# Score stacks of attention filled with rows of zeros to 64 rows

## Chip, cores and metric

One Trainium2 chip, one of its cores. The metric is the device time of one launch in microseconds, the median of several runs; the launch computes two layers of a small model.

## What is computed

The reference takes x of 4 x 1024 tokens of 256 channels. Layer 0 is a layer norm, causal attention with 16 heads of 16 channels, times silu of a mixture of 8 experts; layer 1 is a linear recurrence times silu of a feed-forward network. The change concerns the scores of the first attention:

```
q = jnp.einsum('bld,dhe->blhe', x, Wq)
k = jnp.einsum('bld,dhe->blhe', x, Wk)
v = jnp.einsum('bld,dhe->blhe', x, Wv)
a = jnp.einsum('bqhd,bkhd->bhqk', q, k) / Dh ** 0.5
a = jnp.where(mask, a, NEG_INF)
a = jax.nn.softmax(a, axis=-1)
o = jnp.einsum('bhqk,bkhd->bqhd', a, v)
```

## The kernel before

The program has four stages, one after the other: `build_project` (norm, queries, keys, values, routing), `build_attend` (attention of layer 0), `build_experts`, `build_finish`. Their queues and orders are written out by hand, and engines wait for each other by semaphores.

**Split operands.** Queries and keys are each held as two parts, high and low, in DRAM (`g.qk_parts`). A score is the sum of three products (`TERMS`, L48: high-high, high-low, low-high). They are made in one matmul by stacking the three along the contraction: 3 x 16 = 48 rows (`STACK`, L51). `qst` and `kst` (L688, L689) hold the stacks of four heads, a "quad": two heads side by side in the free dimension (`PAIRS`), two on the two halves of the 128 partitions (`GROUP = 64`, L633). Of the 64 rows of a half, 48 hold terms and two more (`MAXROWS`) hold, on the query side, the negated row maximum in two parts, and ones on the key side. `rows_of(h, count)` (L750) gives the rows of a head: it starts at partition 0 or 64 and has `count` rows.

**Units.** A unit is one batch row and one quad, 16 in all. In a unit PE does three kinds of matmul:

- row matmuls (`row_tile`, L880, matmul L890), 48 of them: scores with queries on the partitions, 48 rows. DVE takes the row maxima from them (L1007 with the causal mask, L1011 without);
- turned matmuls (`slot`, L930), 48 of them in 12 steps: scores with keys on the partitions, 50 rows, so that the maximum is already subtracted. ACT takes the exponential (L975) into `probs`;
- value matmuls (`values`, L909): `vst` of 17 columns (16 of the values and a column of ones) times `probs`, for four heads onto four groups of output partitions, into `outps`; ACT copies it out (L969).

The row matmuls of a unit run one or two units ahead of its turned matmuls, interleaved with those of the unit before (`tiles_beside`). After DVE's last maximum of a unit, PE turns the maxima (L897), ACT copies them to `maxturned` (L957) after the 38th of the 48 turned items, and SP writes them with four small DMAs into the rows behind the terms (`max_rows`, L783 to L789).

**The start of the stage.** SP issues the loads of all four quads of the first batch row (`load`, L776: for each quad 12 transfers of 128 KB through `load_term`, L769, and one of 272 KB for `vst`, L780), then `max_rows(0, 0)`, then two loads of 1 MB for the experts (L822). The keys of the first quad are issued by ACT instead (L986), followed by the 16 small rows of ones (L993). POOL sends 20 groups of tokens to the experts' queues (L835). PE's first row matmul waits for the first quad's 13 transfers (`stack_in`, L883), and the first turned matmul for the four DMAs with the maxima (`max_in`, L923). In the rest of the stage a quad's loads are issued when its buffers are free, three units ahead of their use.

In the last batch row POOL sends the other tokens, and ACT and POOL split the first expert's weights between units (L984, L862). The last unit's row matmuls end about a unit and a quarter before the stage does.

Of the kernel before, what the change touches and what calls it, by code (L numbers as in the profile page):

```python
# [17 lines left out]
F32 = mybir.dt.float32  # L18
# [10 lines left out]
B, L, D = 4, 1024, 256  # L29
H, DH = 16, 16  # L30
# [5 lines left out]
QUADS = H // 4  # L36
QT = L // P
PARTS = 2
VW = DH + 1
E, F = 8, 1024  # L40
FC = F // P
TOPK = 2
CAP = int(1.25 * N / E)
# [5 lines left out]
WCOLS = KC * F  # L49
MATS = 3  # L50
STACK = len(TERMS) * DH  # L51
MAXROWS = PARTS


# [2 lines left out]
PRIME = 16  # L57
# [575 lines left out]
GROUP = 64  # L633
PAIRS = 2
# [36 lines left out]
def build_attend(nc, g, wg, wu):  # L671
# [3 lines left out]
    with ExitStack() as ctx:  # L675
# [51 lines left out]
        LOADS = 2 * 2 * len(TERMS) + 1  # L727
# [22 lines left out]
        def rows_of(h, count):  # L750

            return slice(GROUP * (h % 2), GROUP * (h % 2) + count), h // 2

        def slots(eng, slot):
# [7 lines left out]
            for k in range(TAIL, QUADS * NS + TAIL):  # L762
                slot(B - 1, k)

        def load_term(eng, i, q, side, n):

            st, part = (qst, kst)[side], TERMS[n][side]
            for a in range(2):
                eng.dma_start(st[q][GROUP * a + n * DH:GROUP * a + (n + 1) * DH, :, :].bitcast(F32),  # L769
                              g.qk_parts[side, part, 4 * DH * q:4 * DH * (q + 1), bass.ds(i * L, L)].rearrange(  # L770
                                  "(h a d) t -> a d h t", a=2, d=DH)[a]).then_inc(stack_in[q], 16)

        with nc.Block() as block:
            @block.sync
            def _(sp):
                def load(i, q, keys=True):  # L776
                    for n in range(len(TERMS)):
                        for side in range(1 + keys):
                            load_term(sp, i, q, side, n)
                    sp.dma_start(vst[q][:, :, :], g.v_rows[bass.ds(i * QUADS + q, 1), :, :, :].rearrange(  # L780
                        "o p t c -> p (o t) c")).then_inc(stack_in[q], 16)

                def max_rows(u, q):  # L783
                    sp.wait_ge(max_copied, PRIME + u + 1)
                    for r in range(MAXROWS):
                        for a in range(2):
                            row, first = GROUP * a + STACK + r, (2 * r + a) * PAIRS * QT
                            sp.dma_start(qst[q][row:row + 1, :, :].rearrange("o h t -> o (h t)").bitcast(F32),
                                         maxturned[first:first + PAIRS * QT, :].bitcast(F32)).then_inc(max_in[q], 16)  # L789

                def slot(i, k):
                    unit, s = k // NS, k % NS
                    u = i * QUADS + unit
                    if s == LOAD_NEXT and exists(i, unit - 1) and exists(i, unit + 3):
                        sp.wait_ge(scoreT_done, PRIME + u * 4 * NS)
                        sp.wait_ge(pv_done, PRIME + u * NS)
                        load(i + (unit + 3) // QUADS, (unit + 3) % QUADS)
                    if s in KEEP_OUT:
                        qc = KEEP_OUT[s]
                        if exists(i, unit - qc):  # L800
                            done = unit - qc
                            sp.wait_ge(out_copied, PRIME + (i * QUADS + done) * 2 + qc + 1)
                            row, q = i + done // QUADS, done % QUADS
                            tokens = bass.ds(row * L + qc * BANK, BANK)
                            for h in range(4):
                                head = 4 * q + h
                                sp.dma_start(g.attn_t[head * DH:(head + 1) * DH, tokens],
                                             outT[qc][32 * h:32 * h + DH, :]).then_inc(out_kept[qc], 16)
                                sp.dma_start(g.weight_sums[head:head + 1, tokens],
                                             outT[qc][32 * h + DH:32 * h + VW, :]).then_inc(out_kept[qc], 16)  # L810
                    if s == TURN_MAX and exists(i, unit + 1):
                        max_rows(u + 1, (unit + 1) % QUADS)
                    if isinstance(i, int) and i == B - 1 and k == QUADS * NS - 1:
                        sp.wait_ge(sent, 16 * NT * TOPK)
                        sp.wait_ge(max_done, PRIME + B * QUADS * NTILE)
                        sp.dma_start(g.queue[:, :, :], g.queues[0:CAP, :].rearrange("(t p) d -> p t d", p=P)).then_inc(first_queue_in, 16)

                for q in range(QUADS):
                    load(0, q, keys=q > 0)
                max_rows(0, 0)  # L820
                for m, w in enumerate((wg, wu)):
                    sp.dma_start(g.raw(m).rearrange("p (c f) -> p c f", c=KC),  # L822
                                 w[0].rearrange("(c p) f -> p c f", p=P)).then_inc(expert_in[m], 16)
                slots(sp, slot)
                sp.wait_ge(first_queue_in, 16)
# [53 lines left out]
            def _(pe):  # L879
                def row_tile(row, u, q, t):  # L880
                    h, qt, half = TILES[t]
                    if t == 0:
                        pe.wait_ge(stack_in[q], PRIME + 16 * LOADS * (row + 1))  # L883
                    pe.wait_ge(max_done, PRIME + u * NTILE + t - NSCORE + 1)
                    k0 = half * BANK
                    width = min(BANK, (qt + 1) * P - k0)
                    bank = score[t % NSCORE]
                    wide = max(width, NARROW)
                    part, pair = rows_of(h, STACK)
                    nc.tensor.matmul(bank[:, 0:wide], qst[q][part, pair, qt * P:(qt + 1) * P],  # L890
                                     kst[q][part, pair, k0:k0 + wide], start=True, stop=True).then_inc(score_done, 1)

# [21 lines left out]
                def slot(i, k):  # L914
                    unit, s = k // NS, k % NS
                    u, q, row = i * QUADS + unit, unit % QUADS, i + unit // QUADS
                    qc, j = STEPS[s]
                    off = max(0, (j - qc * TPC) * P)
                    ahead, tiles = tiles_beside(s)
                    tiles = list(tiles) if exists(i, unit + ahead) else []  # L920
                    ahead += unit
                    if s == 0 and exists(i, unit):
                        pe.wait_ge(max_in[q], PRIME + 32 * MAXROWS * (row + 1))  # L923
                    for n, h in enumerate(TURNED_HEADS):
                        m = 4 * s + n
                        if exists(i, unit):
                            free_place(pe, u * ITEMS + m + (m > TURN_AT) - NTURNED)
                            low = min(off, BANK - NARROW)
                            part, pair = rows_of(h, STACK + MAXROWS)
                            nc.tensor.matmul(place(u, m)[:, low:BANK], kst[q][part, pair, j * P:(j + 1) * P],  # L930
                                             qst[q][part, pair, qc * BANK + low:(qc + 1) * BANK],
                                             start=True, stop=True).then_inc(scoreT_done, 1)
                        if tiles:
                            row_tile(i + ahead // QUADS, i * QUADS + ahead, ahead % QUADS, tiles.pop(0))
                        if m == TURN_AT and exists(i, unit + 1):
                            turn_max(u + 1)
                        if n == 2 and s >= LAG and exists(i, unit):
                            values(u, q, s - LAG)
                        if n == 2 and s < LAG and exists(i, unit - 1):
                            values(u - 1, (unit - 1) % QUADS, NS + s - LAG)  # L940
                    assert not tiles
# [12 lines left out]
            def _(act):  # L954
# [4 lines left out]
                def slot(i, k):  # L959
# [20 lines left out]
                    if isinstance(i, int) and i == B - 1 and k in PIECE_AT:  # L980
# [2 lines left out]
                        act.wait_ge(expert_in[m], 16)  # L983
                        nc.scalar.copy(g.parts(m)[0][:, cols], g.raw(m)[:, cols]).then_inc(expert_hi, 1)  # L984

                for n in range(len(TERMS)):  # L986
                    load_term(act, 0, 0, 1, n)
                act.wait_ge(ones_set, PRIME + 2)
                for q in range(QUADS):
                    for a in range(2):  # L990
                        for r in range(MAXROWS):
                            row = GROUP * a + STACK + r
                            act.dma_start(kst[q][row:row + 1, :, :].rearrange("o h t -> o (h t)").bitcast(F32), ones).then_inc(ones_in, 16)  # L993
                copy_max(0)
                slots(act, slot)
# [1004 lines left out]
```

## Time and profile before

| | us |
|---|---|
| median of 3 runs | 1401.4 |
| lowest and highest | 1386.77, 1414.65 |
| the profiled execution | 1399.74 |
| its span | 1398.0 |
| PE busy in it | 1235.2 |
| DVE busy | 989.3 |
| ACT busy | 687.6 |
| POOL busy | 314.1 |

The profile gives for each engine its busy time, and for stretches of the span the granted clock of PE: 1.00 stands for 2.4 GHz, 0.50 for 1.2 GHz, and values between are a mean over both. PEld is PE's loading of weights. DMA share is the mean busy share of the 16 DMA engines. A matmul's form names the weights as rows * columns ("50*128" is 50 rows, 128 columns) and then the moving operand. "DMA" as releaser of a wait means that the data of a transfer was awaited.

### The profile page before, as it was taken

The numbers are of one execution on the slowest core, as the hardware profiler recorded it, in microseconds if no ns is written. First come the engines' busy times: TensorE is split into PE (matmuls) and PEld (weight loads), VectorE is DVE, ScalarE is ACT, GpSimd is POOL, SyncE is SP. The second block draws the span as 40 slices with busy tenths as digits, with TensorE's granted clock in tenths as the row PEclk, the third lists the DMA queues.
The fourth block names the chain that finished last, engine by engine and source line by source line (L and its number), as shares of the span: only waits on it lengthen the run. The fifth ranks groups of instructions, "written<-read, shape, count | busy, mean of one in ns | idle before, by whom it ended". The sixth has DMA issues, their size and how long they took to land. (4 is left out here: it accounts for less than half of the span.)

```text
span 1398.0 us, 22827 instructions
## 1 busy us (share of the span) xinstructions
PE 1235.2 (88%) x8011; PEld 905.6 (65%) x8011; DVE 989.3 (71%) x2494; ACT 687.6 (49%) x1430; POOL 314.1 (22%) x351
## 2 busy tenths in 40 slices
PE   6787458999999999999799999999986679999998
PEld 6666334333333333333299999999976668888887
DVE  7699757999989999782056565555662468888873
ACT  3333103778877877766444445454533323333332
POOL 0022150121112112675000000000041434444110
PEclk9999855999999999876589999999998799999999
DMA  8079795446535644411136234442332512222100
GB/s 297 16 207 228 174 190 124 64 68 95 87 65 80 95 77 71 87 47 48 48 127 207 90 104 162 170 160 74 126 128 64 155 32 61 65 69 70 39 16 31
DMA packets 100596, 144.01 MB, mean 103 GB/s; under 512 B 29749, under 2 KB 65527, under 8 KB 100481
## 3 DMA queue, kind: packets, MB, share of 16 engines
q1 hardware_dynamic: 93536, 127.98, 36.5%
q0 software_dynamic: 6144, 13.65, 3.8%
q10 hardware_dynamic: 800, 0.92, 0.5%
q8 instruction: 64, 1.05, 0.3%
q14 instruction: 52, 0.42, 0.1%
HBM read 92.68 MB, written 52.30 MB: 104 GB/s over the span
## 5 line engine op out<-in xcount | busy, mean ns | idle before, releaser
L975 ACT ACTIVATE probs<-scoreT 128x512 f32<-128x512 f32 (+3 forms) x768 | 328.7, 495 | 127.8 <-PE scoreT L930 118.8
L890 PE MATMUL score<-kst,qst 48*128 48x512 f32 (+2 forms) x768 | 268.3, 440 | 25.7 <-DMA vst<-v_rows 24.0
L930 PEld LDWEIGHTS scoreT<-qst,kst 50*128 50x128 f32 x768 | 134.7, 202 | 234.9 <-ACT probs L975 210.8
L930 PE MATMUL scoreT<-qst,kst 50*128 50x512 f32 (+2 forms) x768 | 258.6, 439 | 23.8 <-ACT probs L975 20.9
L1007 DVE CUSTOM_DVE_ANT_0 score<-score,queue 128x128 f32<-128x128 f32 (+3 forms) x512 | 241.3, 508 | 45.8 <-PE score L890 44.0
L1011 DVE TENSOR_REDUCE rowmax<-score 128x1 f32<-128x512 f32 x256 | 172.7, 685 | 18.5 <-PE score L890 17.1
L909 PE MATMUL outps<-probs,vst 128*17 128x512 f32 (+3 forms) x1536 | 181.4, 548 | 4.1 <-POOL probs L855 1.5
L890 PEld LDWEIGHTS score<-kst,qst 48*128 48x128 f32 x768 | 136.4, 202 | 38.8 <-DMA vst<-v_rows 24.5
L855 POOL TENSOR_SCALAR_AFFINE_SELECT probs<-probs 128x512 f32<-128x512 f32 x128 | 81.5, 637 | 345.3 <-ACT probs L975 345.1
L1400 DVE TENSOR_TENSOR hlo<-hidden,hhi 128x320 fp32r<-128x320 f32 x128 | 80.9, 632 | 76.3 <-ACT hhi L1341 76.3
L1341 ACT CAST hhi<-hidden 128x320 fp32r<-128x320 f32 x128 | 58.9, 460 | 133.8 <-DVE hidden L1396 133.8
L1396 DVE TENSOR_TENSOR hidden<-act_out,ups 128x320 f32<-128x320 f32 x128 | 62.1, 485 | 56.3 <-ACT act_out L1337 34.6
L104 PE MATMUL yps<-split,fhhi 128*128 128x256 f32 x224 | 65.8, 294 | 21.6 <-DVE fhlo L1807 19.3
L1239 POOL TENSOR_TENSOR state<-state,shares 128x1024 f32<-128x1024 f32 x8 | 19.4, 2421 | 288.4 <-DMA shares<-shares_t 288.4
L1752 ACT CAST fhhi<-fhidden 128x512 fp32r<-128x512 f32 x48 | 29.8, 621 | 86.6 <-DVE fhidden L1884 86.6
L1007 DVE DVE_READ_ACCUMULATOR2_ANT rowmax<- 128x1 f32 x512 | 71.4, 139 | 0.0
L1609 POOL DMA_INDIRECT answer<-answers,index x64 | 65.0, 1016 | 23.5 <-issue 17.1
L835 POOL DMA_INDIRECT queues<-xn_all,slots x64 | 63.0, 985 | 15.8 <-issue 15.3
L105 PE MATMUL yps<-split,fhlo 128*128 128x256 f32 x224 | 65.1, 290 | 0.0
L106 PE MATMUL yps<-split,fhhi 128*128 128x256 f32 x224 | 64.9, 290 | 0.0
L1386 DVE TENSOR_TENSOR qlo<-tps,qhi 128x256 fp32r<-128x256 f32 x40 | 16.1, 417 | 63.6 <-ACT qhi L1329 63.6
L909 PEld LDWEIGHTS outps<-probs,vst 128*17 128x17 f32 x1536 | 27.1, 97 | 50.5 <-issue 26.8
(271 smaller groups left out, 3130.7 us busy)
## 6 DMA issues: line engine op xcount, KB each, us to landing
qk_parts<-parts SPq DMA_DIRECT2D x32, 512.0 KB, 3.9
qst<-qk_parts SPq DMA_DIRECT2D x96, 128.0 KB, 6.1
kst<-qk_parts SPq DMA_DIRECT2D x90, 128.0 KB, 7.0
fresh<-in_L_ffn_wg SPq DMA_DIRECT2D x8, 1024.0 KB, 7.4
fresh<-in_L_ffn_wu SPq DMA_DIRECT2D x8, 1024.0 KB, 9.5
raw<-in_L_ffn_wd SPq DMA_DIRECT2D x8, 1024.0 KB, 11.7
state<-attn_t SPq DMA_DIRECT2D x14, 512.0 KB, 4.2
queues<-zeros SPq DMA_DIRECT2D x10, 512.0 KB, 6.4
```

Of the source, the lines that this page charges most:

```text
L104: nc.tensor.matmul(out, left[0], right[0], start=first, stop=False)
L105: nc.tensor.matmul(out, left[1], right[0], start=False, stop=False)
L106: return nc.tensor.matmul(out, left[0], right[1], start=False, stop=last)
L855: nc.gpsimd.affine_select(out=tile, in_=tile, compare_op=ALU.is_ge, fill=0.0, base=0, pattern=[[0, 4], [1, P]], channel_multiplier=-1).the ...
L890: nc.tensor.matmul(bank[:, 0:wide], qst[q][part, pair, qt * P:(qt + 1) * P], kst[q][part, pair, k0:k0 + wide], start=True, stop=True).then ...
L909: mm = nc.tensor.matmul(outps[32 * h:32 * h + VW, off:BANK], vst[q][:, j, h * VW:(h + 1) * VW], probs[s % 3][:, h, off:BANK], start=j == 0 ...
L930: nc.tensor.matmul(place(u, m)[:, low:BANK], kst[q][part, pair, j * P:(j + 1) * P], qst[q][part, pair, qc * BANK + low:(qc + 1) * BANK], s ...
L975: nc.scalar.activation(probs[s % 3][:, h, off:BANK], place(u, m)[:, off:BANK], ACT.Exp).then_inc(exp_done, 1)
L1007: nc.vector.tensor_tensor_reduce(out=bank, in0=bank, in1=causal[:, BANK - width:BANK], scale=1.0, scalar=-3e38, op0=ALU.add, op1=ALU.max, ...
L1011: nc.vector.tensor_reduce(top, bank, AX.X, ALU.max).then_inc(max_done, 1)
L1400: nc.vector.tensor_tensor(hlo[:, f, cols], hidden[n % 2][:, :], hhi[:, f, cols].bitcast(F32), ALU.subtract).then_inc(hlo_done, 1)
L1609: nc.gpsimd.indirect_dma_start(answer[k][s][:, t, :], None, g.answers, bass.IndirectOffsetOnAxis(ap=index[s][:, k, t:t + 1], axis=0)).then ...
```

## The change

Each half of `qst` and `kst` now begins with 14 rows of zeros (`IDLE = 64 - STACK - PARTS`), the terms follow in rows 14 to 61, the maxima and the ones in rows 62 and 63. The row matmuls use 62 rows, the turned ones 64. The zeros come from rows of `g.answers` that `build_project` has cleared (L265 of before), by 16 new transfers of 14 rows of 8 KB, once at the start of the stage. The first gate of `row_tile` counts four more transfers for each quad.

```
+IDLE = 64 - STACK - PARTS

+        def idle_rows(eng, stack, q):
+            for a in range(2):
+                eng.dma_start(stack[GROUP * a:GROUP * a + IDLE, :, :].rearrange("p h t -> p (h t)").bitcast(F32),
+                              g.answers[E * CAP:E * CAP + IDLE * PAIRS * L // D, :].rearrange(
+                                  "(p c) d -> p (c d)", p=IDLE)).then_inc(stack_in[q], 16)
...
-                eng.dma_start(st[q][GROUP * a + n * DH:GROUP * a + (n + 1) * DH, :, :].bitcast(F32),
+                eng.dma_start(st[q][GROUP * a + IDLE + n * DH:GROUP * a + IDLE + (n + 1) * DH, :, :].bitcast(F32),
...
-                            row, first = GROUP * a + STACK + r, (2 * r + a) * PAIRS * QT
+                            row, first = GROUP * a + IDLE + STACK + r, (2 * r + a) * PAIRS * QT
...
                 for q in range(QUADS):
+                    idle_rows(sp, qst[q], q)
                     load(0, q, keys=q > 0)
...
-                        pe.wait_ge(stack_in[q], PRIME + 16 * LOADS * (row + 1))
+                        pe.wait_ge(stack_in[q], PRIME + 16 * (LOADS * (row + 1) + 4))
...
-                    part, pair = rows_of(h, STACK)
+                    part, pair = rows_of(h, IDLE + STACK)
...
-                            part, pair = rows_of(h, STACK + MAXROWS)
+                            part, pair = rows_of(h, IDLE + STACK + MAXROWS)
...
+                idle_rows(act, kst[0], 0)
                 for n in range(len(TERMS)):
                     load_term(act, 0, 0, 1, n)
+                for q in range(1, QUADS):
+                    idle_rows(act, kst[q], q)
                 act.wait_ge(ones_set, PRIME + 2)
...
-                            row = GROUP * a + STACK + r
+                            row = GROUP * a + IDLE + STACK + r
```

SP's queue at the start of the stage, before: the queries of the first quad, its values, then the queries and keys of the second.

```order
L769 DMA qst<-qk_parts 16x2x1024 x6
L780 DMA vst<-v_rows 128x544
L769 DMA qst<-qk_parts 16x2x1024 x2
L769 DMA kst<-qk_parts 16x2x1024 x2
L769 DMA qst<-qk_parts 16x2x1024 x2
```

The same place after the change (`answers` is the source of the zeros; L777 is what was L769, L788 what was L780):

```order
L769 DMA qst<-answers 14x2048 x2
L777 DMA qst<-qk_parts 16x2x1024 x6
L788 DMA vst<-v_rows 128x544
L769 DMA qst<-answers 14x2048 x2
L777 DMA qst<-qk_parts 16x2x1024 x2
L777 DMA kst<-qk_parts 16x2x1024 x2
```

A pair of transfers now stands ahead of each quad's loads, so all eight stand ahead of the first row of maxima.

ACT's queue at the start of the stage, before: its last copy of the stage before, the first quad's keys, the rows of ones, the first cast of maxima.

```order
L435 COPY vrow<-vps 128x64x16
L246 UNCONDITIONAL_BRANCH
L953 UNCONDITIONAL_BRANCH
L769 DMA kst<-qk_parts 16x2x1024 x6
L993 DMA kst<-queue 1x16x128 x16
L957 CAST maxturned<-scoreT 64x128
```

The same place after the change (L1005 is what was L993, L966 what was L957):

```order
L436 COPY vrow<-vps 128x64x16
L247 UNCONDITIONAL_BRANCH
L962 UNCONDITIONAL_BRANCH
L769 DMA kst<-answers 14x2048 x2
L777 DMA kst<-qk_parts 16x2x1024 x6
L769 DMA kst<-answers 14x2048 x6
L1005 DMA kst<-queue 1x16x128 x16
L966 CAST maxturned<-scoreT 64x128
```

Two transfers of zeros stand ahead of the first quad's keys, and six between them and the ones. PE's, DVE's and POOL's orders are as before.

## Rows read from the trace of the kernel before

**Rows 1.** The page: busy time, and granted clock and bytes in 40 slices.

```profile
PE 1235.2 (88%) x8011; PEld 905.6 (65%) x8011; DVE 989.3 (71%) x2494; ACT 687.6 (49%) x1430; POOL 314.1 (22%) x351
...
PEclk9999855999999999876589999999998799999999
...
GB/s 297 16 207 228 174 190 124 64 68 95 87 65 80 95 77 71 87 47 48 48 127 207 90 104 162 170 160 74 126 128 64 155 32 61 65 69 70 39 16 31
```

**Rows 2.** Stretches: length; busy PE, PEld, DVE, ACT, POOL (instructions); clock, DMA share, GB/s.

```profile
170.00:188.30 18.30, 0.00 (x0) 0.00 (x0) 0.48 (x1) 0.00 (x0) 11.95 (x14) 0.50 0.96 140
188.30:213.50 25.20, 22.58 (x49) 12.83 (x49) 24.03 (x83) 0.00 (x0) 8.76 (x9) 0.50 1.05 209
213.50:223.20 9.70, 7.49 (x17) 3.89 (x17) 7.98 (x28) 0.26 (x1) 0.00 (x0) 0.50 1.05 231
223.20:243.00 19.80, 19.75 (x94) 8.83 (x94) 13.86 (x43) 12.13 (x28) 2.54 (x4) 0.50 0.18 68
243.00:403.50 160.50, 149.35 (x1158) 61.66 (x1158) 149.54 (x497) 127.50 (x305) 30.53 (x48) 1.00 0.51 78
403.50:410.50 7.00, 6.95 (x32) 2.47 (x24) 3.47 (x13) 3.60 (x9) 0.14 (x1) 0.53 0.54 107
...
567.50:577.50 10.00, 9.95 (x44) 3.29 (x38) 5.17 (x19) 5.49 (x12) 4.08 (x5) 0.51 0.53 122
...
594.50:611.50 17.00, 16.66 (x77) 5.83 (x74) 11.10 (x33) 11.52 (x24) 12.87 (x14) 0.50 0.14 44
611.50:641.00 29.50, 26.84 (x207) 11.07 (x203) 25.64 (x83) 23.09 (x56) 21.76 (x25) 1.00 0.19 58
641.00:692.00 51.00, 45.15 (x193) 13.68 (x185) 0.00 (x0) 25.48 (x61) 14.85 (x19) 0.51 0.11 33
```

**Rows 3.** The same columns, of two restarts in stages behind attention.

```profile
1035.00:1040.00 5.00, 5.00 (x26) 5.00 (x27) 3.50 (x6) 2.25 (x7) 2.36 (x2) 0.68 0.01 2
...
705.00:710.00 5.00, 5.00 (x29) 5.00 (x29) 3.13 (x5) 2.54 (x6) 0.00 (x0) 0.79 1.05 413
```

**Rows 4.** Timeline of ACT: casts of the maxima (one a unit), last copy.

```profile
249.69 0.26 ACT L957 CAST maxturned<-scoreT 64x128 fp32r<-64x128 f32 x1
...
383.96 0.26 ACT L957 CAST maxturned<-scoreT 64x128 fp32r<-64x128 f32 x1
...
413.30 0.26 ACT L957 CAST maxturned<-scoreT 64x128 fp32r<-64x128 f32 x1
...
547.56 0.26 ACT L957 CAST maxturned<-scoreT 64x128 fp32r<-64x128 f32 x1
...
578.77 0.26 ACT L957 CAST maxturned<-scoreT 64x128 fp32r<-64x128 f32 x1
...
613.61 0.26 ACT L957 CAST maxturned<-scoreT 64x128 fp32r<-64x128 f32 x1 [0.26 <-PE scoreT L897]
...
640.49 0.26 ACT L957 CAST maxturned<-scoreT 64x128 fp32r<-64x128 f32 x1
...
690.93 0.59 ACT L969 COPY outT<-outps 128x512 f32<-128x512 f32 x1 [2.02 <-PE outps L909]
```

**Rows 5.** Groups by form, 247 to 385 us, then 641 to 692 us.

```profile
L930 PE MATMUL scoreT<-qst,kst 50*128 50x512 f32 x122 | 46.5, 454 | 1.1 <-ACT probs L975 0.8
L909 PE MATMUL outps<-probs,vst 128*17 128x512 f32 x248 | 32.6, 597 | 0.7
...
L930 PE MATMUL scoreT<-qst,kst 50*128 50x512 f32 x28 | 16.8, 731 | 0.7 <-ACT probs L975 0.5
L909 PE MATMUL outps<-probs,vst 128*17 128x512 f32 x64 | 15.3, 1046 | 0.0
```

**Rows 6.** Timeline, start of the stage: first row matmuls, row of maxima, first turned matmul.

```profile
188.33 1.12 PE L890 MATMUL score<-kst,qst 48*128 48x512 f32 x4 [24.00 <-DMA vst<-v_rows]
...
214.21 2.52 SPq L788 DMA_DIRECT2D qst<-maxturned  x4
...
223.25 0.76 PE L930 MATMUL scoreT<-qst,kst 50*128 50x512 f32 x1 [1.74 <-DMA qst<-maxturned]
```

## The prediction

> **What bounds the kernel now.** I read the page first for PE's share and for its clock. PE is busy for 1235.2 of 1398.0 us, and the line of granted clocks is 9 nearly everywhere, with two deep hollows, 55 and 87658 [rows 1]. A slice is 35 us, so they lie at about 175 to 245 and 560 to 735 us: at the start and the end of the attention stage, the only stage that the change touches. So the second view is the busy time by stretches, cut where the clock changes [rows 2]. The reader is to see three things in it.
>
> First, with the clock at 1.00 (2.4 GHz) the stage is paced by DVE: 149.54 of 160.50 us busy from 243 to 403.5, the row maxima. PE is about as busy (149.35) but its weights wait for ACT; the unit period is 26.88 us, the distance of the casts at 613.61 and 640.49 [rows 4].
>
> Second, the clock falls to 0.50 (1.2 GHz) in the middle of dense work: at 403.5 for 7 us, at 567.5 for 10 us, at 594.5 for 17 us, at 641 for the rest of the stage [rows 1, 2]. There PE takes the lead: 16.66 of 17.00 us busy, DVE only 11.10 [rows 2].
>
> Third, how the clock comes back. From 223.2 to 243.0 PE is busy 19.75 of 19.80 us at 0.50 [rows 2]: nearly 20 us without a gap before the clock rises. From 594.5 the same: 17 us. In the two stretches of other stages where PE starts again cold with matmuls of 128 rows by 128 columns, 5 us give a mean of 0.68 and 0.79 [rows 3], so the clock was back within 2 to 3.5 us. The forms differ: attention has 50-row (and 48-row) matmuls and 17-column ones [rows 5]. PE's busy time is thus not what separates the two, and the shape is the candidate.
>
> **Part 1: the matmuls.** 768 row and 768 turned matmuls get 62 and 64 rows instead of 48 and 50. Their count, columns, banks and waits stay. A matmul streams its columns, so I price the rows themselves at nothing: the nearest rows are the value matmuls with 128 rows of 512 columns, 597 ns as against 454 ns for the turned ones with 50 [rows 5]; that form is issued twice for each head and four at a time, so the difference is no price per row. Were it one, the turned matmuls would take more and PE has 11 us of slack in 160 [rows 2]; I leave it out.
>
> What they may change is the clock. Here the sum has three terms, each the time that the cold clock costs today.
>
> The start: unit 0's first turned matmul is at 223.25 [rows 6] and its cast at 249.69 [rows 4], 26.4 us. The cast stands after 38 of a unit's 48 turned items; 38/48 of 26.88 is 21.3. So 5.1 us are lost to the cold clock. If the fuller rows bring the clock back in some 5 us instead of 20, about three quarters return: -4.
>
> The dips: casts at 383.96 and 413.30 lie 29.34 apart, 2.5 above the period. From 547.56 to 578.77 it is 31.21, 4.3 above; from 578.77 to 613.61 it is 34.84, 8.0 above [rows 4]. Together 14.8. The dips come once in many units in otherwise equal work, so the stage stands close to where the clock falls, and a third more rows should move it well away. I take 13 of them.
>
> The tail: from the last cast at 640.49 to the last copy at 690.93 are 50.4 us [rows 4], DVE has nothing to do [rows 2], PE is busy 45.15 of 51 at 0.51. At full clock the PE part would be 22.6; its 5.9 of idle stay, and ACT has 25.48 of its own [rows 2], so I put the tail at 31: a full gain of 19. But the row matmuls are gone there. What is left is turned matmuls (16.8 us of 512 columns) and value matmuls of 17 columns (15.3 us) [rows 5], and the second sort isn't widened. I take half, -9: warm for a part of it, then cold as now.
>
> Sum of the clock terms: 4 + 13 + 9 = 26 us less.
>
> The Trainium skill, in "TensorE: Matmul & The Clock Gate" (section "What's actually happening"), says that the clock follows how busy PE has been lately, and its sections "LDWEIGHTS (loading the stationary operand)" and "Why this matters for your kernels" that fewer rows take the same time as 128. Read as busy time alone, filled-up rows would bring nothing, and the three clock terms would be zero. The 19.75 of 19.80 busy us at half clock [rows 2] speak against that reading; but they do not prove that rows rather than output columns are what is missing. That is the second rival.
>
> **Part 2: the zeros.** 16 new DMAs (two halves, two stacks, four quads), each 14 rows of 8 KB: 16 x 114,688 B = 1.84 MB. Eight stand on SP's queue, one pair ahead of each quad's loads, and eight on ACT's, a pair ahead of the first keys and six behind them. They run once; the later loads write only the other rows. They fall just where DMA is the bound: from 170 to 223.2 the share is 0.96 to 1.05 [rows 2], and the bytes there are 18.3 x 140 + 25.2 x 209 + 9.7 x 231 = 10.07 MB in 53.2 us, 189 GB/s. So 1.84 MB are 9.7 us.
>
> Who waits? The first row matmul waits until 188.33 for the first quad's loads [rows 6]. Four of the new DMAs stand ahead of it now, 0.46 MB, at 140 GB/s 3.3 us later. Then 25 us of row maxima paced by DVE (24.03 of 25.20) [rows 2] shift with it. The row of maxima is issued at 214.21 and would be issued at 217.5; but it queues on SP behind all loads of four quads, and lands today at about 223, when PE has waited for it [rows 6]. With 9.7 us more bytes ahead it lands at about 233. The 3.3 us are contained in that, not added. Unit 1's first row matmuls, done before 222, have the same cover as now. From there every unit is as long as before, so the shift goes to the end: +10. Bounds: the fastest slice of the page, 297 GB/s [rows 1], gives 6.2; 140 GB/s [rows 2] gives 13.1, and below zero nothing speaks, since bytes are only added. I take 10, by the mean of the same stretch.
>
> The page "DMA: Bandwidth & Descriptors" of the Trainium skill (section "Why a DMA increments its semaphore by 16 and not by 1") says that a transfer is spread over as many engines, up to 16, as divide its outermost count. That would put 14 rows on 14 engines, and the term would be 16/14 of 9.7, 11 us. No row here shows a transfer of 14 rows.
>
> The issues themselves: eight more on SP at about 0.5 us of a queue that has 12 us to spare before 214, and eight on ACT ahead of the ones, whose user starts at 223. Both are hidden. The changed start of the 16-row loads (row 14 instead of 0) I price at nothing: in the steady part they have three units of time, and share 0.51 of DMA [rows 2].
>
> **Sum.** 1399.7 (the profiled execution; the span is 1398.0) + 10 - 26 = 1384. The median of the three runs is 1401.4, 1.7 above the profiled one, and the runs spread over 28 us, which dips that come or stay away would explain.
>
> **Rivals.**
> A. The tail stays at full clock to its end and all dips go: 1399.7 + 10 - 5 - 15 - 19 = 1371. For it: turned matmuls get a third more rows. Against: the tail never recovered in 50 us, even with PE at 45 of 51, and half its PE time is the form that isn't widened.
>
> B. The rows change nothing in the clock, because what keeps it low is the 17 columns of the value matmuls, or because zeros or a half-filled group of rows count as before. Then only the zeros' price is left, on SP's queue ahead of the maxima: 1399.7 + 10 = 1410, slower than before. It decides as soon as the clock returns less than 10 us. For it: the start stretch with row matmuls alone (188 to 213) is cold too, though there PE waits for DVE, so it says little. Against: nothing but the comparison of forms.
>
> C. The clock's dips go, the tail stays as it is: 1399.7 + 10 - 17 = 1393. The clock fell exactly when the row matmuls ended, at 641.
>
> D. The loads are hit harder: the first gate and the maxima add (3.3 + 13.1), the clock unchanged: 1416; for more than 2% slower the zeros would have to cost 28 us, over 4 times their bytes at the fastest rate.
>
> **Chances.** Forecast 0.36, A 0.17, B 0.25, C 0.17, D 0.05. The range of 8 in 10 reaches from just under A to between B and D: 1368 to 1413. A measurement of this kernel can tell about 2% from no change, 28 us: faster takes most of A and a little of the forecast, 0.20; slower 0.03; the same 0.77.
>
> **What would show it.** Right, if the granted clock after unit 0's start is 1.00 within about 5 us, if no stretch of 0.50 lies between 250 and 640, and the casts lie 26.9 us apart throughout. The DMA step is right if the first turned matmul starts near 233 and the first row matmul near 192. The tail step is right if the clock falls some 10 to 25 us after the last row maximum. Wrong: stretches of 0.50 as long and as many as now (B); PE's mean time of a turned matmul of 512 columns at full clock above 454 ns (rows would have a price of their own); a first turned matmul before 229 or after 237 (the bytes mis-sized).

## The result, and the profile after

| | before | changed |
|---|---|---|
| median, 20 runs each | 1405.4 us | 1388.31 us |
| lowest and highest | 1386.77, 1424.06 | 1382.27, 1404.39 |
| profiled execution's span | 1398.0 us | 1388.9 us |

The ratio is 0.9925, 95% interval 0.9899 to 0.9951: about 10 us faster, clear of zero, but under the 2% bound. The ratio leaves out slow executions, those more than 1.5% above the fastest of their kernel, eight of the 20 before and one of the 20 after, which is why the medians lie further apart (17 us).

The page of the changed kernel, busy time and granted clock:

```profile
PE 1209.8 (87%) x8011; PEld 895.9 (65%) x8011; DVE 985.9 (71%) x2494; ACT 686.4 (49%) x1430; POOL 314.2 (23%) x351
...
PEclk7599755999999999998599999999998789999999
```

PE is busy 25 us less with the same 8011 matmuls. In the clock's line the hollow at the start of attention is still there, the one at its end has shrunk from 87658 to 85. (The 75 at the line's start lies in the first stage, which is computed as before.)

The stretches of the attention stage after the change, with the columns of [rows 2]:

```profile
169.70:195.20 25.50, 0.00 (x0) 0.00 (x0) 0.48 (x1) 0.00 (x0) 17.77 (x20) 0.50 1.00 144
195.20:220.50 25.30, 22.66 (x49) 12.90 (x49) 24.03 (x83) 0.00 (x0) 2.92 (x3) 0.50 1.05 209
220.50:235.20 14.70, 7.42 (x17) 3.83 (x18) 7.98 (x28) 0.26 (x1) 0.00 (x0) 0.50 1.01 216
235.20:241.50 6.30, 6.28 (x30) 3.45 (x30) 5.37 (x16) 4.54 (x11) 1.27 (x2) 0.50 0.40 163
241.50:552.00 310.50, 288.80 (x2229) 118.55 (x2226) 288.83 (x959) 247.56 (x588) 57.89 (x91) 1.00 0.47 79
...
580.00:609.50 29.50, 25.57 (x194) 10.16 (x193) 24.98 (x82) 24.03 (x57) 26.55 (x28) 1.00 0.17 50
...
636.50:647.70 11.20, 9.36 (x69) 3.36 (x69) 0.00 (x0) 8.47 (x24) 7.65 (x10) 1.00 0.11 35
647.70:683.50 35.80, 31.16 (x133) 9.20 (x125) 0.00 (x0) 17.38 (x41) 7.45 (x11) 0.52 0.12 36
```

Against [rows 2]: after the first turned matmul the clock is back in 6.3 us instead of 20, and stays at 1.00 for 406 us in one piece, to 647.7. The wait ahead of the first row matmul has grown from 18 to 25.5 us, the stretch behind it that waits for the maxima from 9.7 to 14.7. The tail (from ACT's last cast of maxima to its last copy) starts at 1.00 and falls after 11 us. PE's busy share at full clock is the same in both kernels, 149.35 of 160.50 us before [rows 2] and 288.80 of 310.50 after, so PE's mean busy share does not separate the kernel whose clock falls from the one whose clock does not.

The three rows that answer to [rows 6], on the timeline:

```profile
195.25 1.12 PE L899 MATMUL score<-kst,qst 62*128 62x512 f32 x4 [31.60 <-DMA vst<-v_rows]
...
221.14 2.52 SPq L796 DMA_DIRECT2D qst<-maxturned  x4
...
235.22 0.76 PE L939 MATMUL scoreT<-qst,kst 64*128 64x512 f32 x1 [6.78 <-DMA qst<-maxturned]
```

The stage's first DMA is issued at 169.76 (170.44 before), so the first turned matmul is 65.5 us behind it instead of 52.8, and PE waited 6.78 us for the maxima, not 1.74.

ACT's casts and last copy, to be laid beside [rows 4]:

```profile
257.02 0.26 ACT L966 CAST maxturned<-scoreT 64x128 fp32r<-64x128 f32 x1
...
552.38 0.26 ACT L966 CAST maxturned<-scoreT 64x128 fp32r<-64x128 f32 x1
...
579.73 0.26 ACT L966 CAST maxturned<-scoreT 64x128 fp32r<-64x128 f32 x1
...
609.39 0.26 ACT L966 CAST maxturned<-scoreT 64x128 fp32r<-64x128 f32 x1
...
636.54 0.26 ACT L966 CAST maxturned<-scoreT 64x128 fp32r<-64x128 f32 x1
...
682.10 0.59 ACT L978 COPY outT<-outps 128x512 f32<-128x512 f32 x1 [1.93 <-PE outps L918]
```

From these rows and those of before the two executions can be added up. Stage start -0.7; first turned matmul 52.8 to 65.5, +12.7; from there to the next cast 26.4 to 21.8, -4.6; from that cast to the last one 390.8 to 379.5, -11.3; last cast to last copy 50.4 to 45.6, -4.9. Sum -8.8, and the span is 9.1 shorter.

The form of the turned matmul, 257 to 395 us, beside [rows 5]:

```profile
L939 PE MATMUL scoreT<-qst,kst 64*128 64x512 f32 x124 | 47.0, 452 | 1.1 <-ACT probs L984 0.8
```

452 ns with 64 rows, 454 with 50: the rows themselves cost nothing here.

### The profile page after: what moved, and what is told of

Its sections match the earlier page's. It is cut to its first block and busy times, and to the rows that moved or that the text cites. A ratio compares the mean times of both kernels' runs of the same rounds, so it can differ in the third digit from the quotient of the medians.

```text
span 1388.9 us, 22843 instructions
## 1 busy us (share of the span) xinstructions
PE 1209.8 (87%) x8011; PEld 895.9 (65%) x8011; DVE 985.9 (71%) x2494; ACT 686.4 (49%) x1430; POOL 314.2 (23%) x351
## 3 DMA queue, kind: packets, MB, share of 16 engines
q10 hardware_dynamic: 1024, 1.84, 0.9%
## 5 line engine op out<-in xcount | busy, mean ns | idle before, releaser
L899 PE MATMUL score<-kst,qst 62*128 62x512 f32 (+2 forms) x768 | 259.8, 427 | 32.9 <-DMA vst<-v_rows 31.6
L939 PEld LDWEIGHTS scoreT<-qst,kst 64*128 64x128 f32 x768 | 128.3, 191 | 229.4 <-ACT probs L984 209.8
L939 PE MATMUL scoreT<-qst,kst 64*128 64x512 f32 (+2 forms) x768 | 248.7, 420 | 30.6 <-ACT probs L984 22.7
L918 PE MATMUL outps<-probs,vst 128*17 128x512 f32 (+3 forms) x1536 | 168.7, 512 | 5.5 <-POOL probs L864 2.1
L899 PEld LDWEIGHTS score<-kst,qst 62*128 62x128 f32 x768 | 131.0, 194 | 45.8 <-DMA vst<-v_rows 32.1
L105 PEld LDWEIGHTS yps<-split,fhhi 128*128 128x128 f32 x224 | 44.3, 198 | 22.2 <-DVE fhlo L1819 19.1
```

The costliest lines, as they stand in the source:

```text
L105: nc.tensor.matmul(out, left[0], right[0], start=first, stop=False)
L918: mm = nc.tensor.matmul(outps[32 * h:32 * h + VW, off:BANK], vst[q][:, j, h * VW:(h + 1) * VW], probs[s % 3][:, h, off:BANK], start=j == 0 ...
```

## The experiments

The rows of the table come from one profiled execution each: start of the stage to the first row matmul (S0) and to the first turned matmul (T0), how long after T0 the clock was back, time at 0.50 between that and the last cast ("dips"), second cast to last cast ("middle", 14 units), last cast to last copy ("tail"), all in us. In "zeros alone", "57 rows" and "turned alone" the row matmuls keep their 48 rows.

| run | rows of a turned matmul | S0 | T0 | back | dips | middle | tail |
|---|---|---|---|---|---|---|---|
| before | 50 | 17.9 | 52.8 | 19.6 | 34.1 | 390.8 | 50.4 |
| before, again | 50 | 17.3 | 53.2 | 61.2 | 90.1 | 421.9 | 51.5 |
| zeros alone | 50 | 23.8 | 63.1 | 7.1 | 51.2 | 395.5 | 44.9 |
| 32 columns | 50 | 17.3 | 51.7 | 25.8 | 85.3 | 410.6 | 48.0 |
| before + tail matmuls | 50 | 17.5 | 50.5 | 36.6 | 37.5 | 394.2 | 34.9 |
| 57 rows | 57 | 21.0 | 60.8 | 8.0 | 30.7 | 391.4 | 46.1 |
| turned alone | 64 | 26.2 | 62.5 | 6.4 | 0 | 379.6 | 45.6 |
| changed | 64 | 25.5 | 65.5 | 6.2 | 0 | 379.5 | 45.6 |
| late zeros of ACT | 64 | 22.2 | 61.2 | 7.3 | 0 | 379.7 | 36.9 |
| zeros written | 64 | 18.9 | 52.0 | 7.6 | 0 | 379.6 | 42.1 |
| + early maxima | 64 | 18.9 | 52.0 | 7.4 | 0 | 379.8 | 45.4 |
| + tail matmuls | 64 | 18.9 | 52.0 | 13.2 | 0 | 380.3 | 34.9 |
| + both | 64 | 18.9 | 52.0 | 13.2 | 0 | 380.3 | 34.9 |

Zeros alone, 57 rows and turned alone issue the same transfers at the start and run the same row matmuls, and still S0 reads 23.8, 21.0 and 26.2 in them. So a difference of a few us in S0 between two single traces shows nothing.

**The zeros alone.** The kernel before with the changed kernel's transfers, into rows 50 to 63 that no matmul reads.

```
+                first = GROUP * (a + 1) - IDLE
+                eng.dma_start(stack[first:first + IDLE, :, :].rearrange("p h t -> p (h t)").bitcast(F32),
...
                 part, pair = rows_of(h, STACK)
...
                             part, pair = rows_of(h, STACK + MAXROWS)
```

> The kernel before with the same 16 transfers of zeros, into rows 50 to 63 of each half, where no matmul reads them; matmuls of 48 and 50 rows as before. Theory 1 (filled rows lift the clock, the transfers only cost): the first turned matmul starts 12 to 13 us later after the start of the stage than before (52.8 us), near 65 us; stretches of 0.50 come again between 250 and 640 us or at least the cold start of unit 0 lasts about 20 us; time about 12 us above the kernel before, ratio 1.008. Rival (the start alone, by its different timing, or chance removed the dips): no stretch of 0.50 in the middle, as after the change, and the time within 5 us of the kernel before.

Measured: ratio 1.0055, interval 0.9993 to 1.0117, so some 8 us slower where 12 were expected, and just not clear of no loss at all; first turned matmul at 63.1 us; three dips. Two of its stretches at half clock:

```profile
489.00:496.00 7.00, 6.88 (x31) 2.38 (x32) 3.64 (x15) 3.78 (x8) 0.00 (x0) 0.54 0.85 141
537.40:558.00 20.60, 20.55 (x100) 8.04 (x96) 12.75 (x42) 11.58 (x27) 1.95 (x4) 0.50 0.70 99
```

The later start does not take the dips away; what takes them away is what the matmuls read. The transfers by themselves cost 10 us of start in this trace. Two of the changed kernel's other gains are here too, with 50 rows: the clock was back in 7.1 us, and the tail took 44.9 us, against 45.6 in the changed kernel. So neither the fast return at unit 0 nor the shorter tail is shown to come from the rows.

**The kernel before, once more.**

> The kernel before, once more under the profiler. Theory 1 (with 50 rows the stage stands close to where the clock falls, so that dips come by chance): stretches of 0.50 again between 250 and 640 us, at other places than before. Rival (they are tied to events of the program, as the loads at 395 us): the same places, 403, 567 and 594.

Measured: 1437.27 us in its one run, more than any of the 20 executions above; the clock fell at 329.2, 363.3, 585.2, 622.7 and 663.7 and first came back 61 us after the first turned matmul. Four of the stretches:

```profile
329.20:349.70 20.50, 20.45 (x96) 8.08 (x96) 12.54 (x41) 11.38 (x26) 1.82 (x4) 0.50 0.70 102
349.70:363.30 13.60, 12.50 (x103) 5.37 (x105) 12.88 (x44) 10.47 (x28) 3.37 (x6) 1.00 0.04 10
363.30:383.80 20.50, 20.45 (x96) 7.95 (x88) 12.62 (x41) 11.46 (x27) 1.90 (x4) 0.50 0.65 100
...
622.70:639.80 17.10, 16.27 (x78) 6.63 (x78) 9.47 (x32) 9.75 (x21) 12.40 (x13) 0.50 0.15 48
```

PE is busy 20.45 of 20.50 us at half clock, with DVE at 12.5. One kernel's executions differ by the dips: its middle took 390.8 us in one and 421.9 in the other, against 379.6 without any. Most dips lie elsewhere than those of [rows 2], but not all are free. All six traces with 50 or 57 rows have a dip that starts 11 to 21 us after the 14th of the 16 casts, as at 594.4 before (cast at 578.77) and at 622.7 here (608.64). In that unit PE is less busy than elsewhere at full clock: with 64 rows, where it never falls, 25.57 of 29.50 us. So in these traces the place is in part the program's, and the rows decide whether a dip comes there; both theories had a part of it.

**The turned matmuls alone.** As the zeros alone, and one line:

```
-                            part, pair = rows_of(h, STACK + MAXROWS)
+                            part, pair = rows_of(h, GROUP)
```

> As the run with the zeros alone, but the turned matmuls read all 64 rows; the row matmuls keep 48. Theory 1 (the rows count, in proportion): half of the widening, so unit 0 comes back to 1.00 in 10 to 15 us rather than 20, dips rarer than before, tail as after the change (there are no row matmuls there): cold from about 648 us plus the shift, 24.. 46 us from last cast to last copy. Rival (only the pair of halves filled together counts): clock as before.

Measured, the stretch from the clock's return to its fall:

```profile
242.00:645.00 403.00, 371.21 (x2846) 151.18 (x2847) 361.10 (x1194) 322.83 (x767) 125.61 (x167) 1.00 0.46 76
```

No dip in 403 us and a middle of 379.6, as in the changed kernel; the time was 1392.59 us in its one run. More than expected: in this trace the turned matmuls do all of it, with the row matmuls at 48.

**57 rows.** The same line with `rows_of(h, 57)`.

> As the run with the turned matmuls alone widened, but to 57 rows instead of 64. Theory 1 (the clock follows the number of rows): between the two, at most one dip between 250 and 640 us, unit 0 back at full clock after 10 to 20 us; the tail as before. Rival (only a full half of 64 rows counts): dips as in the kernel before, three or more.

Measured, its longest dip and one of two short ones:

```profile
345.10:365.60 20.50, 20.45 (x96) 7.97 (x90) 12.59 (x41) 11.44 (x27) 1.87 (x4) 0.50 0.65 101
604.50:611.30 6.80, 6.39 (x26) 1.84 (x26) 3.73 (x15) 4.35 (x10) 5.85 (x6) 0.50 0.24 69
```

Three dips, 30.7 us, one of them long, and 1400.36 us in its one run: more dips than I had said, and just below the least of the five traces with 50 rows (34.1). One trace does not size a graded effect, so whether the number of rows counts gradually stays open; that 57 don't do is shown.

**32 columns.** The value matmuls of the kernel before get 32 columns instead of 17, the 15 more being what lies behind in `vst` (DVE clears 15 columns at its end for the last head); their output rows are read by nobody.

```
-                        mm = nc.tensor.matmul(outps[32 * h:32 * h + VW, off:BANK], vst[q][:, j, h * VW:(h + 1) * VW],
+                        mm = nc.tensor.matmul(outps[32 * h:32 * h + 32, off:BANK], vst[q][:, (4 * j + h) * VW:(4 * j + h) * VW + 32],
```

> The kernel before, rows untouched, but the value matmuls use 32 weight columns for each head instead of 17: the 15 more are the columns that lie behind in vst, and their output rows are read by nobody. Theory 1 (clock follows how much of the array a matmul fills, rows and columns alike): the tail stays at 1.00, last cast to last copy 30 to 33 us instead of 50.4, dips in the middle gone, unit 0 back in about 5 us; time 30 to 38 us below before, ratio 0.974 to 0.98. Rival (rows alone count): clock as before, time as before, ratio 1.00.

Measured: ratio 0.9995, interval 0.9924 to 1.0065. The matmuls' form, and two of four long dips:

```profile
L909 PE MATMUL outps<-probs,vst 128*32 128x512 f32 x412 | 55.0, 603 | 1.2
```

```profile
295.50:316.00 20.50, 20.45 (x96) 8.35 (x96) 12.40 (x41) 11.23 (x26) 1.68 (x4) 0.50 0.70 103
329.60:350.10 20.50, 20.42 (x96) 8.42 (x96) 12.40 (x41) 11.23 (x26) 1.68 (x4) 0.50 0.68 103
```

My theory as I had put it here, rows and columns alike, falls: 85 us of dips and a tail of 48.0, in an execution of 1417.45 us where the median of this kernel is 1415.73. Wider weights cost nothing (603 ns against 597) and gain nothing. With it falls the half of rival B that laid the low clock on the 17 columns.

**The zeros written by engines.** DVE clears quads 0 and 1, GpSimd quads 2 and 3, while both wait for the loads; no transfer of zeros.

```
-                eng.dma_start(stack[GROUP * a:GROUP * a + IDLE, :, :].rearrange("p h t -> p (h t)").bitcast(F32),
...
+                rows = stack[GROUP * a:GROUP * a + IDLE, :, :].rearrange("p h t -> p (h t)").bitcast(F32)
+                eng.memset(rows, 0.0).then_inc(idle_set, 1)
...
+                pe.wait_ge(idle_set, PRIME + 16)
                 for t in range(NTILE):
                     row_tile(0, 0, 0, t)
```

> The changed kernel with its zeros written by DVE (quads 0 and 1) and GpSimd (quads 2 and 3) while both wait for the first loads, instead of by transfers. Theory 1: the transfers' price goes: first row matmul 18 to 21 us and first turned matmul 53 to 56 us after the start of the stage (65.5 in the changed kernel, 52.8 before); clock as in the changed kernel, no dip in the middle; time 9 to 12 us below the changed kernel, ratio to before about 0.985. Rival (the later start is due to the wider gate or the 16-row loads that begin at row 14): start still over 60 us, time as the changed kernel.

Measured: 1375.7 us median, ratio 0.9814, interval 0.9712 to 0.9917. First row matmul, maxima, on the timeline:

```profile
189.06 1.12 PE L901 MATMUL score<-kst,qst 62*128 62x512 f32 x4 [25.01 <-DVE kst L771]
...
215.01 2.53 SPq L796 DMA_DIRECT2D qst<-maxturned  x4
```

The first turned matmul is 52.0 us behind the start instead of 65.5, and so it is in the other three traces without the transfers: all of the start's loss came from them. Eight clearings of 1.76 us on DVE end about when the loads did, so the first row matmul is only 1 us later than before.

**ACT's zeros later.** The changed kernel with ACT's six transfers for quads 1 to 3 behind the 16 rows of ones instead of ahead of them. They stand just ahead of ACT's first cast, not behind it as the expectation has it.

```
-                for q in range(1, QUADS):
-                    idle_rows(act, kst[q], q)
...
+                for q in range(1, QUADS):
+                    idle_rows(act, kst[q], q)
                 copy_max(0)
```

> The changed kernel, but ACT issues its six transfers of zeros for quads 1 to 3 behind the first cast of maxima instead of ahead of the ones. Theory 1 (they take their turn on the 16 engines beside the last transfers of the first quad, though they stand behind its keys on their own queue): first row matmul 21 to 22 us after the start of the stage instead of 25.5, and the first turned matmul several us earlier than 65.5, near 60. Rival (only what stands ahead in a queue counts, the rest is slow 8 KB rows): first row matmul stays at 25.

Measured, 1380.67 us in its one run:

```profile
192.56 1.12 PE L899 MATMUL score<-kst,qst 62*128 62x512 f32 x4 [28.27 <-DMA vst<-v_rows]
...
218.45 2.52 SPq L796 DMA_DIRECT2D qst<-maxturned  x4
...
231.57 0.76 PE L939 MATMUL scoreT<-qst,kst 64*128 64x512 f32 x1 [5.81 <-DMA qst<-maxturned]
```

With the stage's start at 170.40 these are 22.2 and 61.2 us, as the theory had them. But the six transfers are issued from 185.16 on, still ahead of the first row matmul, and the three traces with all transfers in their old place spread over 21.0 to 26.2 and 60.8 to 63.1. This one trace lies inside both ranges, so it does not show that the six cost the first row matmul anything.

**Early maxima.** On top of the zeros written, SP loads quads 2 and 3 behind `max_rows(0, 0)`.

```
-                for q in range(QUADS):
+                for q in range(2):
                     load(0, q, keys=q > 0)
                 max_rows(0, 0)
+                for q in range(2, QUADS):
+                    load(0, q, keys=q > 0)
```

> The changed kernel with its zeros written by DVE and GpSimd, and SP loads quads 2 and 3 behind the first row of maxima instead of ahead of it. Theory 1 (what holds the first turned matmul is the bytes ahead of the maxima on SP's queue): it starts 44 to 48 us after the start of the stage, against 52.0 with the zeros written alone; time 5 to 8 us lower, ratio to before 0.976. Rival (the row maxima of unit 0 are the limit anyway, or the gain is given back where unit 2's row matmuls wait for quad 2): start as in the run with the zeros written alone, or unit 0 longer than 22 us.

Measured: 1379.68 us median, ratio 0.9767, interval 0.9691 to 0.9843, which overlaps that of the zeros written (1375.7 us), where 5 to 8 us less were expected; and the start has not moved:

```profile
215.15 2.52 SPq L796 DMA_DIRECT2D qst<-maxturned  x4
...
216.40 6.57 PE L903 MATMUL score<-kst,qst 62*128 62x256 f32 x13 [0.52 <-DVE rowmax L1021]
...
222.25 1.05 PE L943 MATMUL scoreT<-qst,kst 64*128 64x512 f32 x2
```

The first turned matmul no longer waits for a DMA (no idle time in its row), but PE's order has 16 row matmuls of unit 1 ahead of it, and DVE paces those to 222. In the kernel before, the maxima's DMA and these row matmuls ended within 2 us of each other [rows 2, 6]. My theory fell: the bytes were one of two limits at the same place.

**Matmuls in the tail.** On top of the zeros written, a matmul into an unread bank beside each turned matmul that has no row matmul.

```
+                        elif exists(i, unit) and not exists(i, unit + 1 + (s >= FIRST_TILES)):
+                            if n == 0:
+                                pe.wait_ge(max_done, PRIME + B * QUADS * NTILE)
+                            part, pair = rows_of(ROW_HEADS[n], GROUP)
+                            nc.tensor.matmul(score[n][:, 0:BANK], qst[q][part, pair, 0:P],
+                                             kst[q][part, pair, 0:BANK], start=True, stop=True)
```

> The changed kernel with its zeros written by DVE and GpSimd, and beside each turned matmul that has no row matmul beside it (the end of unit 14 and unit 15, 64 of them) an additional matmul of 512 columns on 64 rows of the other half of the array, into a score bank that nobody reads. Theory 1 (the tail falls to 1.2 GHz because the row matmuls are gone): the clock stays 1.00 to the end of the stage, last cast to last copy 30 to 34 us instead of 42 to 46; time 9 to 13 us below the run with the zeros written alone, ratio to before about 0.972. Rival (the value matmuls or waits for ACT bring the clock down): still 0.50 from about 645 us, and the extra matmuls cost time, tail 48 us or more.

Measured: 1370.76 us median, ratio 0.9713, interval 0.9644 to 0.9782. The stretch from the last cast to the last copy:

```profile
626.30:661.50 35.20, 32.84 (x252) 12.36 (x252) 0.00 (x0) 25.62 (x63) 14.98 (x19) 1.00 0.16 48
```

The clock stays at 1.00 to the stage's end, the tail is 34.9 us, against 42.1 without these matmuls. The median is 5 us below the zeros written, where 9 to 13 were expected, and the two intervals overlap. This version beats both kernels: its interval ends at 0.9782, the changed kernel's begins at 0.9899. The run with both steps:

> The two steps together: zeros written, quads 2 and 3 loaded behind the maxima, additional matmuls in the tail. Theory 1: the gains add, 15 to 20 us below the run with the zeros written alone, 1355 to 1362 us, ratio to before 0.965 to 0.97. Rival: one of them gives nothing, as said for it.

Measured: 1370.12 us, ratio 0.9712, interval 0.9642 to 0.9783: the same as the tail's matmuls alone and above the 1355 to 1362 expected, since the early maxima give nothing.

**Tail matmuls in the kernel before**, with its 50 rows.

> The kernel before with the 64 additional matmuls in the tail, of 50 rows as its turned ones. Theory 1 (the tail's clock hangs on there being a matmul in each half of the array): last cast to last copy 34 to 40 us if the clock is 1.00 when the tail begins, while dips in the middle stay as before; if the clock falls once in the tail it comes back within 20 us. Rival (64 rows are needed too): the tail falls to 0.50 and stays, 46 us or more.

Measured, 1392.71 us in its one run; a dip in the last quarter and then the tail:

```profile
595.00:616.00 21.00, 20.66 (x99) 8.02 (x97) 13.88 (x40) 12.85 (x28) 15.34 (x16) 0.51 0.13 41
...
644.80:680.00 35.20, 32.81 (x252) 12.34 (x252) 0.00 (x0) 25.62 (x63) 14.98 (x19) 1.00 0.17 48
```

The tail is 34.9 us at full clock with 50 rows too, while the dips stay. So in the tail the 14 rows are not needed. What the added matmuls bring is not shown: they put a second stream beside the turned matmuls, and they also fill PE's gaps, from 9.36 of 11.20 us busy at full clock in the changed kernel's tail to 32.84 of 35.20. No run parts the two.

## Why the prediction was right and wrong

The forecast's main mechanism held: the filled rows took the dips away. The range held the time too, but the gain was too large: 16 us forecast, 9 in the two traces, 10 (7 to 14) by the ratio. **The step that failed is the tail, "I take half, -9": it measured -4.9, and not even that is shown to come from the rows.** Of the 7.2 us between the sum of the terms and the two traces the tail makes 4.1, the transfers 2.7 and the dips 1.7; start and stage start give 1.3 back. Term by term:

- Rows cost no time (0): right, 452 and 454 ns.
- Dips, -13: measured -11.3, all of them gone. The 7 traces of kernels with 64 rows have none in 380 us each; the 5 with 50 rows have 34 to 90 us of them, and turned alone differs from zeros alone only in what the turned matmuls read. Whether 64 rows never fall is not shown: the longest of the 20 executions of the changed kernel took 1404.39 us at a mean clock of 0.912, the profiled one 1390.81 at 0.920, and no trace of the longer one is kept. Of the 14.8 us that I had put down to dips, 3.5 weren't: the middle of 14 units takes 379.5 and not 376, above all as the unit from 579.73 to 609.39 takes 29.7 us at a clock of 1.00, and does so in every trace with 64 rows. In that unit POOL is busy 26.55 of 29.5 us with the next stage's weights and the sends; that this is the cause wasn't tried.
- Start, -4: measured -4.6 from the first turned matmul to the next cast, 26.4 to 21.8 us. But zeros alone, with 50 rows and the same late start, has 22.2, so here the later start is as good an account as the rows. Where the first turned matmul starts early (T0 50.5 to 53.2) the rows do tell: four traces with 64 rows are back in 7.4 to 13.2 us, four with 50 in 19.6 to 61.2.
- Zeros' transfers, +10: measured +12.7, just inside the bounds; the three other traces with the transfers in the same place have T0 at 60.8 to 63.1, 8 to 10 us more than the kernel before. The first row matmul was to come 3.3 us later; it came 7.6 later here, 3.1 to 8.3 in the other three. Why it varies so stays open. The end at the first turned matmul was still set by bytes ahead of the maxima, as forecast, only slower in this trace. I took 189 GB/s; the same 1.84 MB in 12.7 us are 145, near the 140 of the stretch's beginning [rows 2]. The Trainium skill says in "DMA: Bandwidth & Descriptors" (section "Why a DMA increments its semaphore by 16 and not by 1") that a transfer runs on as many engines, up to 16, as divide its outermost count, and that only these engines post a signal. The trace agrees: SP's queue has 224 packets more for its 8 new transfers, 28 each, 14 of 8 KB and 14 of 4 B that signal, so 14 engines and not 16. The estimate of the term by that rule was 11.

Queue line of the changed kernel's page; before it had 93536 packets:

```profile
q1 hardware_dynamic: 93760, 128.90, 36.2%
```

- Tail, -9 of a full 19: measured -4.9, and the full gain is 15.5 (50.4 to the 34.9 at full clock with the added matmuls). The 19 came from a tail put at 31. I laid the low clock there half on the missing 14 rows and half on the form of the value matmuls. The runs show neither: widening columns does nothing, zeros alone has the shorter tail with 50 rows (44.9), and added matmuls keep the clock up to the end with 50 rows as with 64. In the 64-row traces without them the fall comes 11 to 29 us after the last cast (tails of 36.9 to 45.6); with 50 or 57 rows it comes 2 to 13 us after it, where the clock was up at that cast (44.9 to 50.4). A gain of about 9 needed a fall some 19 us in, as zeros written had it (42.1). The sign that I gave for the tail step, a fall 10 to 25 us after the last maximum, was met, 11 us after the last cast; but a fall as early as that is worth only about half of the 9. The result is rival C's picture, dips gone and the tail cold for most of its length, with 4.9 us off the tail.

The rule on the clock in "TensorE: Matmul & The Clock Gate" of the Trainium skill (section "What's actually happening"), read as busy time alone, would have made the change a loss of the transfers' price (rival B, 1410). The ratio of 0.9925 beside 1.0055 for the transfers alone contradicts that reading here, as does the same busy share of PE at full clock with and without dips. In the tail and in the unit after the 14th cast PE does have more gaps, and there the traces leave that rule room.

## What to carry to other kernels

When the granted clock falls while PE is busy without gaps, look at the shape of what it is busy with: here the clock fell now and then with turned matmuls of 50 rows, beside row matmuls in the other half of the array, and in seven traces with 64 rows, of which 14 are zeros, it never did in the stage's middle. Write such filler with an engine that is waiting anyway, not by transfers in a stretch where DMA is the bound: that was 13.5 us of start (65.5 and 52.0) and 12.6 us between the medians of two otherwise equal kernels (1388.3 and 1375.7, of separate series). Before moving a transfer, see what else ends at the same time; here the maxima's DMA and DVE's row maxima ended within 2 us of each other, and removing one gave nothing.

## What I had not expected of the hardware

- Zeros count: with 14 rows of zeros on both sides the clock stays at 2.4 GHz through the stage's middle (7 traces of 7, against 0 of 5 without), though they add nothing to any sum.
- With 57 rows the clock still fell three times in one trace (30.7 us), with 64 never in seven; 32 instead of 17 weight columns changed nothing (ratio 0.9995, interval 0.9924 to 1.0065).
- With 50 rows PE was busy 20.45 of 20.50 us and still at half clock; the stretch of 20.5 us comes eight times in three traces (before again, zeros alone, 32 columns), and at the start the clock was once back only after 61 us.
- Matmuls whose results nobody reads shorten the kernel: with 64 of them in the tail it takes 34.9 us, against 36.9 to 51.5 in the ten traces without.
